# Second attention of a two-layer kernel: where the turned maxima and turned outputs pass

### Which function is being tuned?

```python
q = rope((xn @ wq + bq))             # 16 heads of 16
k = rope((xn @ wk + bk))
att = jnp.einsum('bhtd,bhsd->bhts', q, k) / sqrt(16)
att = softmax(where(causal, att, -inf), axis=-1)
y = jnp.einsum('bhts,bhsd->bhtd', att, v)
```

### What does the change do?

Turned maxima and turned outputs leave the stream of row scores and take banks of the ring `so`, in an order fixed ahead (`ring`), between key scores. ScalarE empties them: for maxima one scaled copy in float32 (`mfull`) and one in float16 (`mT[:, 0]`), for outputs one copy of the bank (`turned`). GpSimd subtracts the two copies of the maxima and multiplies the outputs by the reciprocals; VectorE keeps the reciprocal, now from `turned` in SBUF. GpSimd's 64 scatters of the table, a loop at the phase's start before, are put one behind each of these operations, at most five in a group.

```diff
-        def stream(quarters, turned):
-            out = []
-            for (ahead, qc), t in zip(quarters, turned):
-                chunks = quarter(ahead, qc)
-                out += chunks[:2] + ([("t",) + t] if t else []) + chunks[2:]
...
+        work = np.cumsum([sum(w + HW for _, _, _, w in x[4]) for x in run])
+        slot_of = [min(u for u in range(2 * NS) if step_work[u + 1] * work[-1] >= w * step_work[-1]) for w in work]
+        kept = [k for k, x in enumerate(run) if x[1] == 0]
         tail, tail_slot = [run[k] for k in kept], [slot_of[k] for k in kept]
         LEAD, RUN = len(lead), len(run)
...
+        TURNED = 4
+        turnings = {}
+        for qc in range(SPB):
+            h = 2 * (ends[qc] + 1) + TURNED
+            turnings.setdefault(h % (2 * NS), []).append(("o", h // (2 * NS), qc))
+        turnings.setdefault(2, []).append(("t", 0, 2))
+        for ahead, qc in ((0, 3), (1, 0), (1, 1)):
+            closed = max(u for u, x in zip(slot_of, run) if x[1:3] == (ahead, qc))
+            turnings.setdefault(closed + 2, []).append(("t", ahead, qc))
+        def turned_before(g, u):
+            return [(kind, g + by, qc) if kind == "t" else (kind, g - by, qc) for kind, by, qc in turnings.get(u, [])
+                    if (g + by < NGROUPS if kind == "t" else g >= by)]
+        turn_after = [len(quarter(0, 0)) + 1, len(quarter(0, 0)) + len(quarter(0, 1)) + 1]
+        ring = {("t", 0, 0): 0, ("t", 0, 1): 1}
+        for g in range(NGROUPS):
+            for u in range(2 * NS):
+                for x in turned_before(g, u) + [("k", g, 2 * u), ("k", g, 2 * u + 1)]:
+                    ring[x] = len(ring)
+        ring["o", NGROUPS - 1, SPB - 1] = len(ring)
...
-        counts = dict(s1=2 * RUN, mx=RUN, neg=SPB, mstep=SPB, m_in=G * PART * SPB, st=NV, ex=NV, pv=NS, oc=SPB,
-                      y_out0=SPB // 2, y_out1=SPB // 2, rden=SPB)
+        counts = dict(s1=2 * RUN, mx=RUN, neg=SPB, mfull=SPB, mlow=SPB, m_in=G * PART * SPB, pv=NS, oc=SPB,
+                      y_out0=SPB // 2, y_out1=SPB // 2, turned=SPB, rden=SPB, divided=SPB)
...
+        def wait_free(e, x):
+            if ring[x] >= NST:
+                e.wait_ge(ex_taken, ring[x] + 1 - NST)
...
-                    pool.tensor_copy(idx[:], keep["dest"][:, :, bass.ds(i, 1)].rearrange("p k o -> p (k o)")).then_inc(scat_copy, 1)
-                    pool.tensor_copy(tok[:], keep["mark"][:, :, bass.ds(i, 1)].rearrange("p k o -> p (k o)")).then_inc(scat_copy, 1)
+                    if i > 0:
+                        pool.wait_ge(scattered, 16 * TOPK * i)
+                        pool.sem_inc(passed, 1)
+                    pool.tensor_copy(idx[:], keep["dest"][:, :, i:i + 1].rearrange("p k o -> p (k o)")).then_inc(scat_copy, 1)
+                    pool.tensor_copy(tok[:], keep["mark"][:, :, i:i + 1].rearrange("p k o -> p (k o)")).then_inc(scat_copy, 1)
...
-                scatter(0)
-                with pool.Fori(1, NT) as i:
-                    pool.wait_ge(scattered, 16 * TOPK * i)
-                    pool.sem_inc(passed, 1)
-                    scatter(i)
+                def low_part(g, qc):
+                    ev.wait(pool, "mfull", g, qc + 1)
+                    pool.wait_ge(ex_taken, ring["t", g, qc] + 1)
+                    ev.done(pool.tensor_tensor(mT[:, 1], mfull[:], mT[:, 0], ALU.subtract), "mlow")
+                def divide(g, qc):
+                    ev.wait(pool, f"y_out{qc % 2}", g, qc // 2)
+                    ev.wait(pool, "rden", g, qc + 1)
+                    sums = turned[:, qc % 2].rearrange("p (t h w) -> p t h w", t=TT, w=HW)
+                    out = yout[:, qc % 2].rearrange("p t (h d) -> p t h d", d=HD)
+                    ev.done(pool.tensor_tensor(out, sums[:, :, :, 0:HD], rden[:, qc % 2].unsqueeze(3).to_broadcast([P, TT, G, HD]),
+                                               ALU.mult), "divided")
+                low_part(0, 0)
+                low_part(0, 1)
+                scattering = 0
+                for g in range(NGROUPS):
+                    for u in range(2 * NS):
+                        for kind, of, qc in turned_before(g, u):
+                            (low_part if kind == "t" else divide)(of, qc)
+                            if scattering < min(5 * g + 5, NT):
+                                scatter(scattering)
+                                scattering += 1
                 pool.wait_ge(scattered, 16 * TOPK * NT)
                 pool.wait_ge(soon.xev.sem["named"], 1)
                 for q in range(2):
                     soon.gather(pool, 0, q)
+                divide(NGROUPS - 1, SPB - 1)
             @block.tensor
             def _(pe):
...
-                    if i == 0 and (not first or v >= NST):
-                        ev.wait(pe, "ex", g, v - NST + 1)
+                    at_ring = ring["k", g, v]
+                    if i == 0:
+                        wait_free(pe, ("k", g, v))
...
-                    last = pe.matmul(so[:, v % NST, at:at + w], ks[rows, r, p, kt * P:(kt + 1) * P],
+                    last = pe.matmul(so[:, at_ring % NST, at:at + w], ks[rows, r, p, kt * P:(kt + 1) * P],
                                      qs[rows, r, p, q0:q0 + w], start=True, stop=not diag)
                     if not diag:
-                        ev.done(last, "st")
+                        last.then_inc(st, 1)
...
-                def turn_maxima(g, it, n, items, k):
-                    _, ahead, qc = items[k]
-                    at = n + k
-                    if at >= NP1:
-                        ev.wait(pe, "mx", it, at + 1 - NP1)
-                    ev.wait(pe, "neg", g + ahead, qc + 1)
-                    pe.transpose(p1[:, at % NP1, 0, 0:P], negmax[:], ident[:]).then_inc(ev.sem["s1"], 2)
-                def turn_outputs(g, n, items, k):
-                    _, back, qc = items[k] if k < len(items) else ("o", 0, SPB - 1)
-                    at = n + k
-                    ev.wait(pe, "mx", g, at + 1 - NP1)
-                    if back > g:
-                        last = pe.transpose(p1[:, at % NP1, 0, 0:P], ident[:], ident[:])
-                    else:
-                        ev.wait(pe, "oc", g - back, qc + 1)
-                        for t in range(TT):
-                            cols = slice(t * P, (t + 1) * P)
-                            last = pe.transpose(p1[:, at % NP1, 0, cols], osb[:, qc % 2, cols], ident[:])
-                    last.then_inc(ev.sem["s1"], 2)
...
+                def turn_maxima(g, qc):
+                    x = "t", g, qc
+                    ev.wait(pe, "neg", g, qc + 1)
+                    wait_free(pe, x)
+                    pe.transpose(so[:, ring[x] % NST, 0:P], negmax[:], ident[:]).then_inc(st, 1)
+                def turn_outputs(g, qc):
+                    x = "o", g, qc
+                    ev.wait(pe, "oc", g, qc + 1)
+                    wait_free(pe, x)
+                    for t in range(TT):
+                        cols = slice(t * P, (t + 1) * P)
+                        last = pe.transpose(so[:, ring[x] % NST, cols], osb[:, qc % 2, cols], ident[:])
+                    last.then_inc(st, 1)
...
-                    while due_now and items[due_now[0]][0] != "c":
-                        rows_alone(g, r, use, g, LEAD, items, due_now[0])
-                        due_now = due_now[1:]
+                    for kind, of, qc in turned_before(g, 2 * s + p):
+                        (turn_maxima if kind == "t" else turn_outputs)(of, qc)
                     paired = due_now[:1]
...
-                        it, n = outputs_at(g, qc - 2) if qc >= 2 else outputs_at(g - 1, qc + 2)
-                        ev.wait(act, "s1", it, 2 * n)
+                        act.wait_ge(st, ring["o", g if qc >= 2 else g - 1, (qc + 2) % SPB] + 1)
...
+                def take_maxima(g, qc):
+                    x = "t", g, qc
+                    src = so[0:QROWS, ring[x] % NST, 0:P]
+                    act.wait_ge(st, ring[x] + 1)
+                    ev.wait(act, "m_in", g, G * PART * qc)
+                    ev.done(act.activation(mfull[:], src, ACT.Copy, scale=1.0 / LIFT), "mfull")
+                    act.activation(mT[:, 0], src, ACT.Copy, scale=1.0 / LIFT).then_inc(ex_taken, 1)
+                def take_outputs(g, qc):
+                    x = "o", g, qc
+                    act.wait_ge(st, ring[x] + 1)
+                    if g > 0 or qc >= 2:
+                        ev.wait(act, "divided", g, qc - 1)
+                    act.activation(turned[:, qc % 2], so[:, ring[x] % NST], ACT.Copy).then_inc(ex_taken, 1)
                 def group(g, r, use, first, more):
                     for s in range(NS):
                         width = steps[s][1][-1][1] + steps[s][1][-1][2]
-                        if not first or s >= NE // G:
-                            ev.wait(act, "pv", g, s - NE // G + 1)
                         for h in range(G):
+                            if h % PAIRS == 0:
```

(158 more changed lines are left out.)

### What did one profiled run look like?

The page is one execution under the profiler, slowest core; times in us unless marked ns, Lnnn a source line. Parts: engine busy times, 40 slices in busy tenths (PEclk is TensorE's granted clock), DMA queues, the critical chain, the costliest instruction groups (busy, mean ns, idle before and its releaser), DMA issues. The chain is left out here.

```text
span 3191.1 us, 66526 instructions
## 1 busy us (share of the span) xinstructions
PE 2885.2 (90%) x26519; PEld 1729.6 (54%) x26520; DVE 2551.3 (80%) x3560; ACT 1893.5 (59%) x3430; POOL 675.7 (21%) x1035
## 2 busy tenths in 40 slices
PE   5888888872899999999999999999899999999987
PEld 3555555551334343343343333433488888888975
DVE  5888888877899999999999999999256665666567
ACT  2555555540588888888888888888723332332234
POOL 1333333341232322000000000000132243332300
PEclk9999999985799999999999999999899999999999
DMA  2223333335222112222221122202121222212349
GB/s 80 68 84 89 90 93 93 89 91 103 51 55 53 24 37 55 55 55 53 55 51 21 42 55 55 53 22 89 50 74 34 67 80 74 72 41 72 101 149 313
DMA packets 252584, 230.21 MB, mean 72 GB/s; under 512 B 60909, under 2 KB 234989, under 8 KB 252013
## 3 DMA queue, kind: packets, MB, share of 16 engines
q1 hardware_dynamic: 235896, 192.32, 22.9%
q0 software_dynamic: 16384, 33.64, 3.3%
HBM read 124.21 MB, written 101.06 MB: 71 GB/s over the span
## 5 line engine op out<-in xcount | busy, mean ns | idle before, releaser
L1749 ACT ACTIVATE at_ex<-at_so 128x512 f32<-128x512 f32 (+1 forms) x2304 | 1182.5, 575 | 333.9 <-PE at_so L1582 159.9
L1787 DVE TENSOR_REDUCE at_best<-at_p 128x2 f32<-128x1024 f32 (+3 forms) x1280 | 1280.6, 1058 | 95.9 <-PE at_p L1602 70.6
L1621 PE MATMUL at_so<-at_qs,at_ks 50*128 50x512 f16 (+3 forms) x2560 | 722.0, 352 | 11.1 <-ACT at_ex L1749 6.1
L1602 PE MATMUL at_p<-at_ks,at_qs 48*128 48x512 f16 (+3 forms) x2560 | 673.4, 358 | 56.6 <-DVE at_best L1787 54.1
L1692 PE MATMUL at_so<-at_ex,at_vs 128*32 128x256 f32 (+2 forms) x8704 | 699.0, 393 | 0.0
L2023 ACT ACTIVATE e_hh<-e_hb,e_b1now 128x512 fp32r<-128x512 f32 x256 | 176.6, 690 | 518.8 <-PE e_hb L1957 504.5
L1621 PEld LDWEIGHTS at_so<-at_qs,at_ks 50*128 50x128 f16 x2560 | 185.0, 93 | 469.9 <-ACT at_ex L1749 409.7
L1257 POOL DMA_INDIRECT e_xg<-s_xn,e_token x128 | 143.4, 1121 | 1345.3 <-DVE e_token L1252 1223.0
L1987 PE MATMUL e_ob<-e_w2h,e_hh 128*128 128x256 f32 x1024 | 295.2, 288 | 15.2 <-DVE e_og L2094 15.2
L1692 PEld LDWEIGHTS at_so<-at_ex,at_vs 128*32 128x32 f32 x8704 | 171.7, 108 | 228.8 <-issue 113.8
L1988 PE MATMUL e_ob<-e_w2l,e_hh 128*128 128x256 f32 x1024 | 291.8, 285 | 0.0
(11 more groups left out here) (267 smaller groups left out, 4492.8 us busy)
## 6 DMA issues: line engine op xcount, KB each, us to landing
s_v<-a_v SPq DMA_DIRECT2D x64, 256.0 KB, 3.1
s_qk<-a_part SPq DMA_DIRECT2D x128, 128.0 KB, 2.4
at_vs<-s_v SPq DMA_DIRECT2D x32, 512.0 KB
s_eo<-at_empty SPq DMA_DIRECT2D x16, 1024.0 KB
e_w<-w SPq DMA_DIRECT2D x16, 1024.0 KB, 7.6
f_rows<-s_eo SPq DMA_DIRECT2D x32, 512.0 KB, 8.1
at_qs<-s_qk SPq DMA_DIRECT2D x96, 128.0 KB
at_ks<-s_qk SPq DMA_DIRECT2D x96, 128.0 KB
```

Of the source, the lines that this page charges most:

```text
L1602: last = pe.matmul(out, qs[rows, buf, p, qt * P:(qt + 1) * P], ks[rows, buf, p, ch * SEG:ch * SEG + w], start=True, stop=ch != qc)
L1621: last = pe.matmul(so[:, v % NST, at:at + w], ks[rows, r, p, kt * P:(kt + 1) * P], qs[rows, r, p, q0:q0 + w], start=True, stop=not diag)
L1749: ev.done(act.activation(ex[:, v % NE, 0:width], so[:, v % NST, 0:width], ACT.Exp, scale=exp_scale), "ex")
L1787: last = dve.tensor_reduce(best[:, row:row + PAIRS * TT + 1:PAIRS * TT, ch], p1[:, at % NP1, :, to:to + w], AX, ALU.max)
```

### How fast was the old version?

| what | value |
|---|---|
| median of 3 runs (lowest to highest) | 3190.57 us (3189.42 to 3197.15) |
| the profiled execution: its time, its span | 3192.86 us, 3191.1 us |
| TensorE busy | 2885.2 us (90%) |
| VectorE busy | 2551.3 us (80%) |
| ScalarE busy | 1893.5 us (59%) |
| GpSimd busy | 675.7 us (21%) |

### What did the forecast say?

The prediction took TensorE, VectorE and ScalarE as almost level in the second attention's sixteen groups of about 91 us; cheaper turnings would save 2 us a group, 32 us in all, giving 3160 us, range 3128 to 3198.

### Faster or slower?

New time over old: 0.9963, so close to no change.

The changed kernel takes 3181.36 us (median of 18 runs, 3172.99 to 3189.95), the kernel before 3193.0 us beside it (18 runs, 3189.42 to 3197.88): a ratio of 0.9963, 95% interval 0.9955 to 0.9971. It is faster by 0.37%, about 12 us, where 30 were forecast; 3181 lies inside the range of 3128 to 3198.

The account below looks back on a forecast made before the run.

Parts of the forecast that it names:

- nearly level: Second attention, steady part: in 90 us TensorE busy 86.4, VectorE 84.0, ScalarE 74.7; after the change nearer level.
- VectorE's small operations on turned maxima and outputs: Per turning 0.27 and 0.28 us for maxima, 0.42 for outputs: 3.9 us a group taken from VectorE.
- the 4.6 of the sum: ScalarE's added copies, two of 64x128 and one of 128x512: 4 x 1.14 = 4.6 us a group.
- The saving: Eight turnings a group, each costing some 0.5 us instead of 0.75: 2 us a group, 32 us in all.
- The price of 0.75 us: Cost of one turning in the ring of row scores, from value-product spacings of 1.98 against 1.24 us; 6 us a group.
- GpSimd's scatters, spread over the groups: Table scatters on GpSimd, expected done before the next turning needs it; no cost given.
- the strongest way to a slower kernel: ScalarE, in order, waits for the maxima's shared tile, starving the key ring some 3 us a group: about 3206 us; slower 0.18.
- ScalarE's copies had eaten the gain: Two-tile experiment's second rival: copies cost what VectorE saved, the wait hides in slack; 3176 to 3182 us, no chance given.
- the maxima come too late for TensorE: Two-tile experiment's first rival: longer way of maxima too slow, TensorE waits for rows of qs; above 3170 us, no chance given.

### Why was the prediction off by more than half?

**Main cause.** Without one new wait the change would have made a group about 2.5 us shorter (there are sixteen); the wait, and with it a slower clock in some groups, took most of that back: ScalarE, which now empties the turned maxima, waits until eight small transfers have read the single tile that the maxima of the quarter before lie in. The trace has 15 such waits, 26.8 us in all, and TensorE's granted clock at its lower level (0.50) behind six of the seven longest. With a second tile alone the kernel took 3147.45 us instead of 3181.36, and its groups 89.10 us instead of 91.36; before the change they took 91.65.

**What was right.** The prediction took TensorE, VectorE and ScalarE as nearly level, and VectorE's small operations on turned maxima and outputs as worth time. That held: with the second tile in place, handing VectorE like work again raised its busy time by 2.57 us a group and cost 1.71 us a group, two thirds of it. VectorE's busy time fell to 81.4 us a group, as forecast. Each copy took ScalarE what was estimated, 0.27, 0.27 and 0.60 us; but the records of successive operations overlap, and its busy time rose by 2.2 us a group and not by the 4.6 of the sum, to 77.8 us where about 80 was forecast. The Trainium skill, "Perfetto Trace Analysis", section Optimizing Scalar/DVE Operations, says that where VectorE is saturated, moving some of its work to ScalarE or even to GpSimd may make sense; the runs agree for this kernel, once the wait is gone (91.65 to 89.10 us a group).

**A term too small.** The saving was put at 2 us a group, 32 us in all, by taking a turning to cost 0.5 us in place of 0.75. Without the wait the groups are 2.55 us shorter, and one turning of maxima read in the trace costs 0.27 us. Alone this would have made the kernel faster than forecast: with the second tile it took 3147.45 us, and 3160 was forecast. The price of 0.75 us came from one pair of spacings between value products; the pair just ahead of it stands 1.83 us apart with no turning between, so it was a rough price to begin with.

**The step that failed.** The sum took the way of the maxima (ScalarE's copies, GpSimd's subtraction, eight transfers) as free of waits, and said that GpSimd's scatters, spread over the groups, should be done before the next turning needs it. GpSimd itself was not late: at all 64 turnings of maxima it was already waiting for ScalarE. But it issued scatters while the eight transfers of the maxima were under way, and in the longest case the wait for these ended 4.3 us behind their last issue, instead of 1.1 in a group without scatters. With the scatters moved away from these two turnings, and the single tile kept, the waits fell from 26.8 to 11.9 us and the kernel to 3158.97 us. The Trainium skill, "DMA: Bandwidth & Descriptors", section SWDGE vs HWDGE vs iDMA, says that queues fed by GpSimd's software and by the hardware are served in turn inside the same transfer engines; the runs agree that scatters near by delay these transfers (26.8 us of waits against 11.9), though no run here shows the turns themselves, and in 2.5 us of the longest wait the transfer engines moved 0 GB/s. What held the landing back stays open.

**Seen, but left out of the sum.** The prediction named this wait as the strongest way to a slower kernel, at some 3 us a group. It came in every one of fifteen groups, with 1.8 us on average, so it belonged in the sum and not beside it. Most of what was needed could be read beforehand. By the order that the edit fixes, ten exponentials lie between the turning of a group's last maxima and that of the next group's first, 6 us at the 0.60 us that the prediction took for one; and the eight issues alone take 4.9 us in the trace of before, with ScalarE, GpSimd and the landing to come on top. There the two turnings stood 8.46 us apart, by VectorE's timeline of the kernel before, so little of this wait showed:

```profile
1506.61 0.27 DVE L1800 TENSOR_SCALAR at_mT<-at_p 64x128 f16<-64x128 f32 x1
...
1515.07 0.27 DVE L1800 TENSOR_SCALAR at_mT<-at_p 64x128 f16<-64x128 f32 x1
```

In the group read of the changed kernel with two tiles the turnings come 6.22 us apart, and with one tile the way through ScalarE, GpSimd and the transfers takes 7.05 us even where no scatter is near: a wait of about 0.7 us (0.71 measured) was built in.

**Not in the prediction at all: the clock.** The fifteen groups of the changed kernel are together 33.9 us longer than with two tiles. The six in which TensorE's granted clock fell to 0.50 are 25.1 us longer than six groups with two tiles, and their waits are 16.1 us of that at most; the other 9 us or so go with the slower clock. Two groups show it side by side, with waits of 1.98 and 1.97 us: 90.81 us with the clock at 1.00, 92.15 us where its mean was 0.98.

**Rivals.** That ScalarE's copies had eaten the gain is excluded, since with the second tile they are all still there and the kernel took 3147.45 us. That the maxima come too late for TensorE is excluded too: with two tiles TensorE has no wait for these transfers in the groups. With VectorE's work put back, 0.84 us a group stayed gained; some 0.6 of that would be the work that was not put back (an estimate, at two thirds of 0.95 us of busy time), and what the freed ring of row scores is worth by itself stays open.

### What carries over to other kernels?

When work moves from a busy engine to another, check each buffer that moves with it: how far apart its uses will be once the kernel is faster, against how long its readers, transfers included, hold it. A wait that costs nothing in front of one engine can be dear on another that works in order and feeds the rest; second tiles of 1 KB a partition in all made 12 us of gain into 47. And transfers put into gaps elsewhere are not free when small, waited-for transfers run beside them: moving two scatters a group away from those transfers took the kernel from 3181.36 to 3158.97 us.

### What did the runs show of the hardware that was not expected?

Behind one gap of 3.4 us without matmuls (1326.60 to 1329.98 us), in a stretch otherwise busy, TensorE worked for some 6 us at a granted clock of 0.50; of two groups with equal waits, the one whose mean clock was 0.98 took 1.34 us longer. The length of the gap alone does not tell when the clock falls: it fell behind gaps between matmuls of 1.11 and 1.39 us, and stayed at 1.00 behind one of 1.40 us. With scattered transfers near by, eight 1 KB transfers were done 4.3 us behind their last issue in the longest case, against 1.1 us in a group without scatters, while their issues took the same 4.9 us and the transfer engines were idle in 2.5 us of the 4.3.
